# Re-ordering the first two steps of a two-layer language tower: projection, head scores, banks and weight scaling

### What is the reference?

```python
h = _L0_tok_ref(x, types, word_emb, pos_emb, type_emb, gamma, beta)   # gather, add, layer norm
h = h + _L0_attn_ref(_layernorm(h), wk, wq, wv)    # softmax((n wq)(n wk)^T) - I, times n softmax(wv)
h = h + _L0_ffn_ref(_layernorm(h), ...)            # below
h = h + _L1_attn_ref(_layernorm(h), Wq, Wk, Wv, Wo)   # causal attention, 16 heads, rotary
h = h + _L1_ffn_ref(_layernorm(h), router, gate, up, down)   # best of 8 experts per token

def _L0_ffn_ref(x, ...):
    h = _rmsnorm(x, gamma1)
    q = h @ Wq + bq                                # 16 heads of 16
    k, v = split((h @ Wdown + bdown) @ Wup + bup)  # latent of 64
    out = softmax(q k^T / 4) v                     # full attention within a sequence of 128
    x = x + (out @ Wo + bo)
    h2 = _rmsnorm(x, gamma2)
    gate = softmax(h2 @ Wg + bg)
    return x + sum_e gate[e] * (h2 @ We[e])        # all 8 experts
```

### What does the change do?

Step 0: VectorE no longer normalises tile 2's embedding and takes its statistics at the end of step -1, but in step 0 after tile 0's row maxima; `attention_normed(2)` comes after tile 3's embedding; GpSimd's `rstd("a1", 0, 2)` moves with it. ScalarE scales the gate and expert weights (`expert_scale`) in step 0, in two halves, instead of at the end of step 1. Step 1: tile 3's first attention uses bank `b6` instead of `b4`, so its scores don't wait for `b_OT`; tile 1's head scores come ahead of tile 3's attention scores, the row maxima ahead of tile 3's attention maximum, and tile 4's embedding after both. TensorE gets idle products: 3, 4 and 2 in step 0 and 5 in step 1.

```diff
--- before.py
+++ after.py
@@ -484,6 +484,7 @@
         def step_0():
             less_values(1)
             positions(3)
+            rstd("a1", 0, 2, 1e-5)
             second_roots(1)
             rstd("a0", 1, 3, 1e-12)
             with_bias(1)
@@ -532,7 +533,7 @@
                 rotated(i + 2 - B)
             if i in (B - 2, B - 1):
                 rstd("d0", (i + 5 - B) % 2, i + 5 - B, 1e-5)
-            if y is not None and i < 0:
+            if y is not None and i < -1:
                 rstd("a1", y % 2, y, 1e-5)
             if i == 6:
                 for k in range(2):
@@ -700,7 +701,7 @@
         def experts(w, r):
             if w == 0 and r == 0:
                 pe.wait_ge(s["we_in"], 16 * E)
-                pe.wait_ge(s["a_done"], 3)
+                pe.wait_ge(s["a_done"], 4)
             if r == 0 and due(4 * w):
                 pe.wait_ge(s["c_y"], 4 * w)
             if r in (1, 2):
@@ -787,8 +788,11 @@
             attention_scores(1, b6)
             pe.wait_ge(s["a_vs"], 2)
             pe.wait_ge(s["a_uT"], 2)
+            idle(3, b7)
             block_scores(0)
+            idle(4, b7)
             output(1, b6)
+            idle(2, b7)
             maxima_values_T(0)
             pe.wait_ge(s["b_V"], 1)
             rows_T(2)
@@ -826,6 +830,7 @@
                 experts(w, 0)
             if i == 1:
                 output(2, b6)
+                idle(5, b7)
             if z is not None:
                 if due(2 * i):
                     pe.wait_ge(s["b_exp"], 2 * i)
@@ -865,10 +870,15 @@
                 experts(w, 1)
             if i == -2:
                 idle(2, b7)
+            if i == 1:
+                pe.wait_ge(s["a_uT"], 4)
+                pe.wait_ge(s["a_vs"], 4)
+                pe.wait_ge(s["b_exp"], 2)
+                block_scores(1)
             if z is not None and i != -1:
-                if u is not None:
+                if i > 1:
                     pe.wait_ge(s["b_OT"], u + 1)
-                attention_scores(z, b4 if i > 0 else b6)
+                attention_scores(z, b4 if i > 1 else b6)
             if n is not None and i >= 0:
                 normed_T(n)
             if i == B:
@@ -877,7 +887,7 @@
             if u is not None:
                 pe.wait_ge(s["b_o"], u + 1)
                 transpose(b5, o_sb0, KD, "b_oT")
-            if t is not None:
+            if t is not None and i != 1:
                 if due(2 * t):
                     pe.wait_ge(s["b_exp"], 2 * t)
                 if z is not None:
@@ -912,7 +922,7 @@
                 if i == -2:
                     idle(8, b7)
                 if i != -1:
-                    output(z, b4 if i > 0 else b6)
+                    output(z, b4 if i > 1 else b6)
             if w is not None and i < B:
                 experts(w, 3)
             if i == B:
@@ -1275,9 +1285,16 @@
                 act.wait_ge(s["b_PV"], t - 1)
             copy(Vg[t % 2].rearrange("p (j g) c -> p j (g c)", j=4), PS[:, 0:4, 0:P], "b_V")
 
+        def expert_scale(k):
+            act.wait_ge(s["we_in"], 16 * E)
+            copy(w_g[:, k, :], w_g[:, k, :], "wf_s", scale=col[:, 2 + k:3 + k])
+            copy(w_e[:, k, :], w_e[:, k, :], "wf_s", scale=col[:, 2 + k:3 + k])
+
         def step_0():
             down_out(0)
+            expert_scale(0)
             attention_rows_out(1)
+            expert_scale(1)
             attention_exp(1, b6)
             attention_values(1)
             maxima_values_out(0)
@@ -1326,7 +1343,7 @@
                 by_gates(w, 1)
             if i == B:
                 xn_T_out(2, b4[:, 0:D])
-            if z is not None and i != -1:
+            if z is not None and i not in (-1, 1):
                 attention_exp(z, b4 if i > 0 else b6)
             if n is not None and i >= 0:
                 normed_T_out(n)
@@ -1338,9 +1355,12 @@
             if i == B:
                 with_maxima_out(0)
                 causal_exponentials(0)
+            if i == 1:
+                attention_exp(3, b6)
+                maxima_values_out(1)
             if z is not None and i != -1:
                 attention_values(z)
-            if t is not None:
+            if t is not None and i != 1:
                 maxima_values_out(t)
             if u is not None:
                 act.wait_ge(s["b_x3"], u + 1)
@@ -1358,11 +1378,6 @@
                 for k in range(KD):
                     copy(w_q[:, k, :], w_q[:, k, :], "wf_s", scale=col[:, k:k + 1])
                     copy(w_d[:, k, :], w_d[:, k, :], "wf_s", scale=col[:, k:k + 1])
-            if i == 1:
-                act.wait_ge(s["we_in"], 16 * E)
-                for k in range(KD):
-                    copy(w_g[:, k, :], w_g[:, k, :], "wf_s", scale=col[:, 2 + k:3 + k])
-                    copy(w_e[:, k, :], w_e[:, k, :], "wf_s", scale=col[:, 2 + k:3 + k])
 
         def xn_T_out(t, src):
             act.wait_ge(s["d_T"], t + 1)
@@ -1645,12 +1660,15 @@
             for part in range(3):
                 blocks_of(0, part)
             attention_max(1, b6)
-            attention_normed(2)
+            row_maxima(0)
             values_ri(1)
-            row_maxima(0)
+            embedding_normed(2, None)
+            dve.wait_ge(s["a_h"], 3)
+            stats("a1", h[:, 2, :], 0, 2)
             attended(1, b6)
             second_stats(1)
             embedded(3)
+            attention_normed(2)
             second_normed(1)
             embedding_normed(3, None)
             dve.wait_ge(s["a_h"], 4)
@@ -1694,7 +1712,7 @@
             if i == B - 1:
                 queries_out(0, b0)
                 keys_out(0, b3)
-            if y is not None:
+            if y is not None and i != 1:
                 embedded(y)
             if i == -3:
                 value_maxima()
@@ -1713,11 +1731,15 @@
                 rotations(i + 2 - B, b1)
             if i == B:
                 causal_maxima(0)
+            if i == 1:
+                row_maxima(1)
             if z is not None and i != -1:
-                attention_max(z, b4 if i > 0 else b6)
-            if y is not None:
+                attention_max(z, b4 if i > 1 else b6)
+            if i == 1:
+                embedded(4)
+            if y is not None and i != -1:
                 embedding_normed(y, z if i == -2 else None)
-            if y is not None and i < 0:
+            if y is not None and i < -1:
                 dve.wait_ge(s["a_h"], y + 1)
                 stats("a1", h[:, y, :], y % 2, y)
             if i == -3:
@@ -1744,7 +1766,7 @@
                     dve.wait_ge(s["c_T"], u - 1)
                 dve.tensor_tensor(x3[u % 2], b5[:, D:2 * D], xb[u % 3], ALU.add).then_inc(s["b_x3"], 1)
             if z is not None and i > 0:
-                attended(z, b4)
+                attended(z, b4 if i > 1 else b6)
             if y is not None and i >= 0:
                 dve.wait_ge(s["a_h"], y + 1)
                 stats("a1", h[:, y, :], y % 2, y)
```

### What did one profiled run look like?

The page is one execution under the profiler, slowest core; times in us unless marked ns, Lnnn a source line. Parts: engine busy times, 40 slices in busy tenths (PEclk is TensorE's granted clock), DMA queues, the critical chain, the costliest instruction groups (busy, mean ns, idle before and its releaser), DMA issues.

```text
span 769.5 us, 16545 instructions
## 1 busy us (share of the span) xinstructions
PE 702.3 (91%) x5969; PEld 480.5 (62%) x5970; DVE 418.6 (54%) x910; ACT 272.7 (35%) x573; POOL 350.1 (46%) x593
## 2 busy tenths in 40 slices
PE   3777999999999999888898999988899999999992
PEld 1455666666666665455665777765457777777771
DVE  2565777777777776554566777664612222222220
ACT  1234444444444443334454565544011111111110
POOL 4644565567666544224344554333033444443431
PEclk9986999999999999999999999999989999999997
DMA  7500000000000000000340478300111111111110
GB/s 193 182 10 15 1 9 14 11 8 9 2 3 1 3 1 2 2 2 1 126 135 21 144 240 250 109 29 29 52 35 42 32 53 48 40 48 48 36 39 7
DMA packets 28053, 39.09 MB, mean 51 GB/s; under 512 B 5645, under 2 KB 21134, under 8 KB 27984
## 3 DMA queue, kind: packets, MB, share of 16 engines
q1 hardware_dynamic: 23088, 27.14, 11.6%
q0 software_dynamic: 4080, 10.23, 4.7%
q10 hardware_dynamic: 816, 0.79, 0.3%
HBM read 31.72 MB, written 7.21 MB: 51 GB/s over the span
## 4 chain that ended last, share of the span: by engine, by line
PE 76%; DVE 7%; POOL 6%; ACT 5%; issue 3%; DMA 2%; SPq 0%; ACTq 0%; POOLq 0%; DVEq 0%
PE PS L676 27%; PE PS L1142 14%; PE PS L1157 8%; PE PS L939 5%; PE PS L670 4%; POOL v_all L579 4%; PE PS L769 2%; ACT v_all L1401 2%; PE PS L817 2%; PE PS L986 2%; PE PS L687 2%; PE PS L854 2%; PE PS L1173 2%; PE PS L945 1%; PE PS L725 1%
## 5 line engine op out<-in xcount | busy, mean ns | idle before, releaser
L676 PE MATMUL PS<-W 128*128 128x256 f32 (+3 forms) x840 | 236.4, 425 | 18.9 <-DMA W<-in_L_attn_wvT 10.7
L676 PEld LDWEIGHTS PS<-W 128*128 128x128 f32 x840 | 133.8, 198 | 82.2 <-issue 43.3
L1142 PE MATMUL PS<-W,late 128*128 x368 | 116.5, 460 | 1.8 <-DVE late L1973 1.8
L1195 ACT ACTIVATE W<-PS 128x256 f32<-128x256 f32 (+1 forms) x178 | 64.8, 382 | 114.5 <-PE PS L670 50.8
L1142 PEld LDWEIGHTS PS<-W,late 128*128 128x128 f32 x368 | 68.0, 190 | 32.9 <-issue 2.3
L434 POOL TENSOR_SCALAR rs<-mv 128x1 f32<-128x1 f32 x80 | 18.3, 229 | 99.0 <-DVE mv L1482 97.4
L629 POOL DMA_INDIRECT out<-v_all,si x23 | 23.2, 1010 | 81.4 <-DVE v_all L1950 81.4
L452 POOL TENSOR_TENSOR rs<-rs,neghalf 128x1 f32<-128x1 f32 x96 | 54.5, 568 | 8.0
L1965 DVE TENSOR_TENSOR v_all<-PS,v_all 128x704 f32<-128x704 f32 x23 | 20.5, 892 | 57.6 <-PE PS L1142 57.6
L572 POOL TENSOR_TENSOR pad<-late 128x256 f32<-128x256 f32 x32 | 22.7, 730 | 62.7 <-DVE late L1802 62.7
L1195 ACT ACTIVATE late<-PS 128x512 f32<-128x512 f32 (+1 forms) x27 | 16.1, 597 | 96.0 <-PE PS L1173 76.6
(11 more groups left out here) (173 smaller groups left out, 1228.5 us busy)
## 6 DMA issues: line engine op xcount, KB each, us to landing
W<-in_gateT SPq DMA_DIRECT2D x8, 704.0 KB, 4.9
W<-in_upT SPq DMA_DIRECT2D x8, 704.0 KB, 6.1
W<-in_downT SPq DMA_DIRECT2D x8, 448.0 KB, 7.5
W<-in_L_ffn_We SPq DMA_DIRECT2D x8, 256.0 KB, 5.8
h_rows<-h SPq DMA_DIRECT2D x16, 128.0 KB, 1.8
W<-in_downT SPq DMA_DIRECT2D x8, 256.0 KB, 6.8
W<-W SPq DMA_DIRECT2D x64, 2.0 KB
xn_rows<-causal SPq DMA_DIRECT2D x8, 128.0 KB, 1.7
```

The costliest lines, as they stand in the source:

```text
L676: ins = pe.matmul(dst, a, b, start=n == 0, stop=n == len(lhsT) - 1)
L1142: ins = pe.matmul(PS[:, 1 + 2 * half + n, 0:IH], xsT[u][:, k, :], w, start=k == 0, stop=k == KD - 1)
L1195: act.activation(dst, src, ACT.Copy, **k).then_inc(s[sem], 1)
```

### What were the times without the change?

| | before |
|---|---|
| median of 3 runs | 775.46 us (772.43 to 775.71) |
| profiled execution | 771.24 us, span 769.5 us |
| TensorE busy | 702.3 us (91%) |
| VectorE busy | 418.6 us (54%) |
| ScalarE busy | 272.7 us (35%) |
| GpSimd busy | 350.1 us (46%) |
| chain that ended last, by engine | PE 76%, DVE 7%, POOL 6%, ACT 5% |
| mean granted clock of TensorE | 0.97 |

### What happened to the run time?

New time over old: 0.9956, so close to no change.

| | before | after |
|---|---|---|
| median of 20 runs each | 774.64 us (770.6 to 777.7) | 770.94 us (767.8 to 776.52) |
| ratio to before | 1 | 0.9956, 95% interval 0.9937 to 0.9975 |
| profiled execution | 771.24 us, span 769.5 us | 770.28 us, span 768.5 us |
| mean granted clock of the profiled execution | 0.970 | 0.975 |

The kernel became 3.7 us faster. The profiled execution of before lies 3.4 us under the median of its kernel, so this pair of traces shows only 1.0 us of it.

The account below looks back on a forecast made before the run. From about 80 us on bound by TensorE, before that by chains through VectorE, GpSimd and ScalarE; 4.5 us gained less 0.3 lost gives 4.2, with clock gain up to 1 us; 775.5 - 4.9 = 770.6 us, range 767.0 to 774.2.

Parts of the forecast that it names:

- fill 4.2 us shorter: Before about 80 us: 4.5 us gained at tile 2's projection together with 0.3 us lost in step 0, 4.2 us.
- better clock from the idle products: In 75 to 80 us, granted clock 0.67 before: if idle products keep it up, up to 1 us more.
- Step 0 worth nothing: Tile 0's projection 2.15 us sooner on VectorE, the same 2.15 us then ahead of tile 1's attended sum: nothing, perhaps 0.5 later.
- Step 1's order worth 4.3 us: Tile 1's head scores no longer wait for tile 4's embedding; row maxima run from near 59.1, not 63.36: 4.3 us.
- my count of 68.7 us for tile 2's projection: Tile 2's projection was to start on VectorE near 68.7 us instead of 73.19: 4.5 us gained.
- Both savings overlap: Step 1: tile 4's embedding and norm, now after the maxima, fill most of what the 4.26 us of weight scaling took.
- The rival outcome of 776.5 us: Tile 4's moved work becomes the chain, the clock drops for all step 2, step 0 loses 2.15 us; no separate chance.

### Why was the prediction right in its number and wrong in its route?

**The main cause.** The change makes the kernel 3.7 us faster (774.64 to 770.94 us, ratio 0.9956), and one part of it is shown to carry this: the scaling of the gate and expert weights on ScalarE, 4.26 us, moved from the end of step 1 into step 0. Moved alone, it gives 771.2 us against 775.35, ratio 0.9955 (0.9932 to 0.9979); put back into the changed kernel, it leaves 774.81 us against 773.95, ratio 1.0014 (0.9983 to 1.0045). In the kernel before, ScalarE had to finish it before copying tile 2's latent, for which the second part of tile 2's projection waits. Two traces of before show that part at 72.44 and 72.70 us, behind a wait for ScalarE of 1.07 us when the first products ran at half rate (2.90 us) and of 2.95 us when they ran at full rate (1.55 us). With the scaling moved alone it starts at 69.43 us, with no such wait. What follows is shorter too: from tile 2's projection on VectorE to its head scores before took 10.90 and 12.38 us in two traces, with a stretch at half rate in it, and 9.20 in both traces of the scaling moved alone, with none.

**The size: near by luck.** The prediction was 770.6 us in a range of 767.0 to 774.2; measured were 770.94 us. But it came from a gain of 4.9 us off 775.5, and the gain was 3.7 us off 774.64. Neither of the two terms of that 4.9, a fill 4.2 us shorter and a better clock from the idle products, is in the traces of the changed kernel; and of the "up to 1 us" of clock the sum takes 0.7 without saying why. It gave 0.63 to faster by over 0.5%, and the median ratio is just inside 0.5%, to which it gave 0.33.

**Step 0 worth nothing: not contradicted by the total, too low in the traces.** The prediction said that what tile 0's projection gains (34.49 instead of 36.16 us on VectorE) is spent again between its row maxima and tile 1's attended sum, with perhaps 0.5 us lost; its sum takes 0.3. With step 0 put back into the old order the kernel took 772.48 us, ratio 0.9962 (0.9927 to 0.9998), not to be told from the whole change. In the traces tile 1's projection comes 2.24 us later than before in each of two pairs (53.22 for 50.98 us, 54.59 for 52.35), and 1.27 us later than with step 0's old order in the changed kernel (51.95). Part of it is clock: the 24 products ahead of that projection took 6.14 us in the changed kernel, and 4.73 and 5.96 us before.

**Step 1's order worth 4.3 us: wrong.** This is the step that failed. The row maxima did come 4.1 us earlier, counted from tile 1's projection (8.27 instead of 12.38 us). But I took this for the end of the chain. With tile 4's embedding and norm moved behind them, the reciprocal that ScalarE needs for tile 3's values fell from 11.53 to 14.83 us, and TensorE waited 4.14 us (4.15 in a second trace) for the values, a wait that my count of 68.7 us for tile 2's projection had not. It came at 74.68 us. From tile 1's to tile 2's projection VectorE took 22.21 and 21.10 us in two traces of before, 21.46 and 21.47 in two of the changed kernel, 18.60 and 18.54 with the scaling moved alone, and 18.10 in the changed kernel with step 1's old order. So the new order costs about 3 us here wherever the scaling is out of the way. The wait is not the whole price: tile 3's output on TensorE comes 15.58 us after tile 1's projection with the new order and 14.60 with the old, 0.98 us; the other 2.38 us of 3.36 are products behind it, at half rate after the wait. With step 1's old order the total was 772.39 us, ratio 0.9986 (0.9955 to 1.0016): the total neither shows the new order as a gain nor, for certain, as a loss.

**Both savings overlap: wrong.** The prediction let the reordering carry the gain and the scaling be swallowed by it. It is the scaling that carries it, and the order that takes time back in the fill.

**The fill 4.2 us shorter: not in these traces.** Tile 2's head scores start at 84.17 and 85.53 us in two traces of the changed kernel and at 84.09 and 85.83 us in two of before. Counted from where TensorE's wait for the first loaded weights ends (14.76 and 16.27 us in the changed kernel, 15.39 and 15.93 before), that is 69.4 and 69.3 us, and before 68.7 and 69.9. With the scaling moved alone the scores start at 79.38 and 79.27 us, 64.1 and 64.2 us behind the end of that wait.

**The clock, up to 1 us: no gain shown from the idle products.** In 75 to 80 us the granted clock rose from 0.67 to 0.98. In its first trace before had half rate from 61 to 72 us and again from 75 to 78, in its second only from 74 to 81; the changed kernel had it from 68 to 75 us and, in the second trace, from 70 to 77. This doesn't come from the idle products: with the changed kernel's order and none of them the clock was 1.00 in 75 to 80 us too. Alone they gave 776.51 us against 775.35, ratio 1.0009 (0.9985 to 1.0034); the change without them took 770.75 us. The rival outcome of 776.5 us needed tile 3's values to become the new chain, the clock to drop in TensorE's gap, and step 0 to lose 2.15 us. In the fill all three happened in some measure, but the drop took step 2's first products, not the whole step, and the total did not become slower.

**What stays open.** With the scaling moved alone the fill is 4.7 to 6.6 us shorter than in the traces of before; the second layer up to its experts then takes 240.7 and 240.8 us, where the changed kernel takes 236.2 twice and before 237.3 and 242.5. So the two kernels of nearly equal time have their gain in different places, and the changed kernel has it, in the traces, behind the fill, where it spends 10.2 us at half rate twice and before 13.6 and 27.3. Why the half-rate stretches of the second layer fall so was not found, and two traces of a kernel don't say how regular it is. So how the moved scaling makes the changed kernel faster is open, though that it is needed is measured: with it put back the total loses its gain, while the one trace of that kernel, of the execution with the least time of twelve, shows only 0.30 us of wait for it. Whether the scaling alone is enough within the changed kernel is open too, as the total with step 1's old order, 0.9986, has an interval with both the whole gain and none in it.

### What carries over to other kernels?

Weight preparation on an off-path engine still sets the pace when the next step's small copy queues behind it: move it to a stretch where that engine idles, and try it alone before the rest (here alone 0.9955, the whole change 0.9956). When a reduction is brought forward, look for what was put behind it, here a reciprocal for whose values a product waited 4.14 us. Where the clock moves between its two levels within a run, one trace of each kernel can hide or invent some microseconds: compare landmarks over two traces, and totals over many runs.

### What did the runs show of the hardware?

The same kernel gets its half-rate stretches at other times in another execution: in the fill of before they began near 31, 41, 61 and 75 us in one trace and near 30, 44 and 74 us in the other, and the totals were 771.24 and 778.73 us. The two traces of the scaling moved alone (0.960 mean clock in both) differ by 0.1 us or so in fill and second layer, so the pattern can also repeat.

The Trainium skill, "TensorE: Matmul & The Clock Gate", Part 1, says that activity releases the throttle and that the hardware's window of observation runs freely and isn't reset when a kernel starts. The changed kernel agrees with the first: towards the end of its 4.14 us wait the granted clock began to fall (0.84 over 65 to 70 us, 0.50 over 70 to 75), TensorE was busy for 4.86 us of the second of these stretches, and from 75 to 80 us the clock was back at 0.98. The unlike starts in the two traces of before (41, 61 and 75 against 44 and 74 us) are what the second would give, but do not prove it.

In the second layer, where all these kernels have the same code, the stretch up to the experts takes 235.1 to 236.2 us with 10.2 us of it at half rate, 237.3 with 13.6, 238.4 with 17.1, 240.3 with 20.5, 240.7 and 240.8 with 23.9, and 242.4 to 242.5 with 27.3. An estimate from these rows: each microsecond at half rate costs about 0.4 us there.

The mean clock of a run is a poor measure of what it loses. In the second trace of after, with a mean of 0.967 instead of 0.975, a half-rate stretch of 13.7 us lay between 8 and 22 us, mostly where TensorE waits for the first loads. From the first products behind that wait to tile 0's projection on VectorE took 19.64 us with it and 19.73 without. The total was 771.58 us against 770.28, and what differs is when the weights had landed for which TensorE waits: its wait of 10.07 us ended at 14.76 us in the first trace, and one of 11.58 us at 16.27 us in the second.
